# Graph network kernel: preparation of the edge data placed in the same stage as the first tables

**Profile.** The page is one execution under the profiler, slowest core; times in us unless marked ns, Lnnn a source line. Parts: engine busy times, 40 slices in busy tenths (PEclk is TensorE's granted clock), DMA queues, the critical chain, the costliest instruction groups (busy, mean ns, idle before and its releaser), DMA issues.

```text
span 4002.1 us, 100845 instructions
## 1 busy us (share of the span) xinstructions
PE 3330.2 (83%) x22515; PEld 2781.0 (69%) x22515; DVE 2945.3 (74%) x8830; ACT 1702.2 (43%) x3949; POOL 2750.0 (69%) x3022
## 2 busy tenths in 40 slices
PE   6899995999978888788888788888788887888885
PEld 4889895999766666566666566666566665666663
DVE  3566667788857777777777677777677777677786
ACT  3344443555424444434444344444344444344444
POOL 1777773677557777667777577777577776677774
PEclk8899997999889999899999899999899999999997
DMA  4899993999445555445555355555355554455553
GB/s 132 292 300 309 303 310 124 305 330 329 160 122 157 157 155 155 121 151 157 157 157 157 117 158 158 157 157 158 115 157 157 157 157 123 150 156 157 157 157 97
DMA packets 392919, 718.87 MB, mean 180 GB/s; under 512 B 69166, under 2 KB 205308, under 8 KB 392713
## 3 DMA queue, kind: packets, MB, share of 16 engines
q0 software_dynamic: 120992, 330.73, 28.8%
q1 hardware_dynamic: 241065, 304.71, 24.7%
q10 hardware_dynamic: 30784, 82.59, 5.3%
HBM read 609.56 MB, written 108.20 MB: 179 GB/s over the span
## 4 chain that ended last, share of the span: by engine, by line
DMA 24%; POOL 12%; DVE 11%; issue 10%; PE 8%; DVEq 4%; ACT 2%; ACTq 0%; POOLq 0%
DMA xg<-gcn_table,src_idx 24%; POOL xg L1137 12%; DVE ring_a L1283 5%; PE ps L1172 3%; PE ps L1155 3%; DVE sums_den L1300 2%; DVEq L203 2%; PE ps L1163 2%; DVE S L1274 1%; ACT ring_b L1207 1%; DVE sums_den L1326 1%; PE ps L1181 1%; DVEq L1300 0%; DVEq L1274 0%; ACT xg L1222 0%
## 5 line engine op out<-in xcount | busy, mean ns | idle before, releaser
L1137 POOL DMA_INDIRECT xg<-gcn_table,src_idx x2080 | 1976.6, 950 | 713.2 <-issue 428.9
L1172 PEld LDWEIGHTS ps<-S,ring_b 128*128 128x128 f32 x8320 | 1153.8, 192 | 903.4 <-ACT ring_b L1207 546.3
L1207 ACT ACTIVATE ring_b<-ring_a,dinv_src 128x256 f32<-128x256 f32 x2080 | 1056.4, 508 | 1621.7 <-DVE ring_a L1283 1620.8
L1172 PE MATMUL ps<-S,ring_b 128*128 128x128 f32 x8320 | 1386.4, 290 | 421.5 <-ACT ring_b L1207 328.2
L1163 PE MATMUL ps<-conv,attr_in 128*128 128x256 f32 x4160 | 1252.9, 384 | 2.6 <-DVE bwd_max L1260 2.6
L1283 DVE TENSOR_TENSOR ring_a<-ps,xg 128x256 f32<-128x256 f32 x2080 | 875.9, 421 | 300.2 <-DMA xg<-gcn_table,src_idx 279.5
L1300 DVE TENSOR_TENSOR sums_den<-sums_den,ps 128x256 f32 x2080 | 860.3, 414 | 187.1 <-PE ps L1172 178.1
L1163 PEld LDWEIGHTS ps<-conv,attr_in 128*128 128x128 f32 x4160 | 637.4, 193 | 5.4 <-DVE bwd_max L1260 4.6
L1274 DVE TENSOR_SCALAR S<-iota_f,dst_rel 128x128 f32<-128x128 f32 x2080 | 632.2, 304 | 5.3 <-PE ps L1172 0.2
L793 POOL TENSOR_TENSOR xg<-xg,ex_rows 128x256 f32<-128x256 f32 x416 | 243.2, 616 | 132.7 <-DMA xg<-x_l_stash 116.0
L561 PE MATMUL ps<-conv,sums_den 128*128 128x128 f32 x1664 | 316.5, 286 | 0.0
(11 more groups left out here) (199 smaller groups left out, 3111.3 us busy)
## 6 DMA issues: line engine op xcount, KB each, us to landing
attr_in<-attr_T SPq DMA_DIRECT2D x520, 256.0 KB, 2.9
sums_den<-xr_table SPq DMA_DIRECT2D x416, 128.0 KB
xg<-x_l_stash SPq DMA_DIRECT2D x104, 512.0 KB, 5.5
xg<-gcn_table,src_idx POOLq DMA_INDIRECT x2080
x_l_stash<-xg ACTq DMA_DIRECT2D x52, 512.0 KB
x_l_stash<-sums_den ACTq DMA_DIRECT2D x52, 512.0 KB
attr_T<-attr_out ACTq DMA_DIRECT2D x104, 256.0 KB, 5.1
attr_in<-in_edge_attr SPq DMA_DIRECT2D x78, 256.0 KB, 5.8
```

Of the source, the lines that this page charges most:

```text
L1137: pool.indirect_dma_start(xgd[:, c, :] if l else xg[:, c, :], None, gcn_table if l else gcn0_table, bass.IndirectOffsetOnAxis(ap=src_idx[: ...
L1172: last = nc.tensor.matmul(o[:, a * P:a * P + P], ring_b[:, c % RING, a * P:a * P + P], S[:, c % RING, :], start=True, stop=True)
L1207: nc.scalar.activation(ring_b[:, c % RING, :], ring_a[:, c % RING, :], ACT.Relu, scale=dinv_src[:, ds(k * NC + c, 1)]).then_inc(c_msg, 1)
```

**Old kernel.**

| | before |
|---|---|
| time, median of 3 executions | 4000.12 us (3997.02 to 4005.15) |
| the profiled execution: its time / its span | 4003.8 us / 4002.1 us |
| mean granted TensorE clock | 0.954 |
| busy over the span: PE / DVE / POOL / ACT | 83% / 74% / 69% / 43% |
| 13 to 73 us (table loop): busy PE / DVE / ACT / POOL | 55.93 / 17.91 / 31.11 / 11.83 us |
| 73 to 104 us: busy PE / DVE / ACT / POOL | 5.39 / 18.18 / 2.54 / 2.00 us |
| 104 to 150 us: busy PE / DVE / ACT / POOL | 37.15 / 20.92 / 13.99 / 35.17 us |

**Computes.**

```python
x_l = (x @ W_l + b_l).reshape(n, H, C)        # n = 3125, H * C = 256
x_r = (x @ W_r + b_r).reshape(n, H, C)
x_j = x_l[src]
g = leaky_relu(x_r[dst] + x_j, 0.2)
alpha = einsum('ehc,hc->eh', g, att) + log(edge_weight)[:, None]
amax = segment_max(alpha, dst)                # then softmax over the edges of each target
out = segment_sum(x_j * alpha[..., None], dst) + bias
x = layernorm(x + out)
for l in range(5):                            # W, root, We, be, gamma, beta of layer l
    xl = h @ W[l] + b[l]
    msg = norm * relu(xl[row] + edge_attr @ We[l] + be[l])
    conv = segment_add(msg, col) + relu(xl + root[l]) / deg[:, None]
    h = act(batchnorm(conv)) + h
```

**Patch.** The second and third blocks become one. The table loop is unrolled in Python over 25 tiles, without the padding tile; the last 128 rows of `xr_table` are stored from the last tile's slot. ACT makes one copy per tile, into `hT`, and the products read their left side from there. The rings of x tiles and of finished rows have four slots (the finished rows lie in `attr_in`). The steps of the third block stand between the tiles on each engine; the loads of rows go ahead of those of parameters; 16 loads of targets for the borders stand between the table stores; POOL and not DVE blanks their buffer. The comparison of targets is made in two halves. The diff, cut to its core:

```diff
-        gw_in, gx_in = sem("gw_in"), [sem(f"gx_in{q}") for q in range(2)]
-        gx_T, gx_copy, gt_mm, gt_row = [ring_sem(n, 2) for n in ("gx_T", "gx_copy", "gt_mm", "gt_row")]
-        gt_out = [ring_sem(f"gt_out{q}", 32) for q in range(2)]
+        gw_in, gx_in = sem("gw_in"), [sem(f"gx_in{q}") for q in range(RING)]
+        gx_T, gx_copy, gt_mm, gt_row = [sem(n) for n in ("gx_T", "gx_copy", "gt_mm", "gt_row")]
+        gt_out = [sem(f"gt_out{q}") for q in range(RING)]
...
             @block.vector
             def _(dve):
-                nc.vector.memset(ring_a[:], 0.0)
+                nc.vector.memset(ring_b[:, 0, :], 0.0)
 
                 nc.vector.memset(rows_i[0:RB, SROW:SROW + 512], NTILE * P + P - 1)
                 nc.vector.memset(rows_i[0:RB, DROW:DROW + 512], FAR)
                 nc.vector.memset(rows_f[0:RB, WROW:WROW + 512], 1.0)
-                nc.vector.memset(chunk_dst, -1)
-
-
+
...
+        def x_tile(t):
+
+            return ring_a[:, t % RING, :] if t < TT - 1 else ring_b[:, 0, :]
+
+        xlr = attr_in[:].rearrange("p g j e -> p (g j e)").rearrange("p (s n) -> p s n", s=RING)
...
-                def store(j, q):
-                    sp.wait_ge(gt_row, of(2 * j + q, 2))
-                    rows = ds((2 * j + q) * P, P)
-                    sp.dma_start(x_l_rows[rows, :], stage[:, q, 0:D]).then_inc(gt_out[q], 16)
-                    sp.dma_start(xr_table[rows, :], stage[:, q, D:2 * D]).then_inc(gt_out[q], 16)
-
-                with sp.Fori(0, JT) as j:
-                    for q in range(2):
-                        store(j, q)
-                for q in range(2):
-                    sp.wait_ge(gt_out[q], 32 * (JT + 1))
...
+                sp.wait_ge(chunk_blank, 1)
+                for t in range(TT):
+                    if t < NC:
+                        first, end = max(0, t * CH - 1), min(E, t * CH + CH + 1)
+                        col = first - (t * CH - 1)
+                        sp.dma_start(chunk_dst[t::NC, col:col + end - first],
+                                     dst[first:end].rearrange("(a e) -> a e", a=1).to_broadcast([H, end - first])
+                                     ).then_inc(chunk_in, 16)
+                    sp.wait_ge(gt_row, t + 1)
+                    sp.dma_start(x_l_rows[t * P:t * P + P, :], xlr[:, t % RING, 0:D]).then_inc(gt_out[t % RING], 16)
+                    sp.dma_start(xr_table[t * P:t * P + P, :], xlr[:, t % RING, D:2 * D]).then_inc(gt_out[t % RING], 16)
+                sp.dma_start(xr_table[TT * P:NP, :], xlr[:, (TT - 1) % RING, D:2 * D]).then_inc(gt_out[TT % RING], 16)
+                for q in range(RING):
+                    sp.wait_ge(gt_out[q], 32 * -(-(TT - q) // RING) + (16 if q == TT % RING else 0))
 
...
-                def load(j, q, rows=P):
-                    pool.wait_ge(gx_T, reuse(2 * j + q))
-                    pool.dma_start(ring_a[0:rows, q, :], x[ds((2 * j + q) * P, rows), :]).then_inc(gx_in[q], 16)
-
-                with pool.Fori(0, JT - 1) as j:
-                    for q in range(2):
-                        load(j, q)
-                load(JT - 1, 0, N - N // P * P)
+                for t in range(TT):
+                    if t >= RING:
+                        pool.wait_ge(gx_T, t - RING + 1)
+                    rows = P if t < TT - 1 else x_last
+                    pool.dma_start(x_tile(t)[0:rows, :], x[t * P:t * P + rows, :]).then_inc(gx_in[t % RING], 16)
+                    if t == RING - 1:
+                        nc.gpsimd.memset(chunk_dst, -1).then_inc(chunk_blank, 1)
+                        nc.gpsimd.memset(hT[:, :, TT * P:NP], 0.0)
...
-                pe.wait_ge(gw_in, 64)
...
-                def turn(j, q):
-
-                    pe.wait_ge(gx_in[q], 16 * (j + 1))
+                def turn(t):
+                    pe.wait_ge(gx_in[t % RING], 16 * (t // RING + 1))
+                    if t >= 2:
...
-                def products(j, q):
-                    pe.wait_ge(gx_copy, of(2 * j + q, 2))
-                    pe.wait_ge(gt_row, reuse(2 * j + q))
+                def products(t):
+                    pe.wait_ge(gx_copy, t + 1)
+                    if t >= 2:
+                        pe.wait_ge(gt_row, t - 1)
                     for i, w in enumerate((wA, wB)):
                         for a in range(HALVES):
-                            last = nc.tensor.matmul(ps[2 + q][:, i * D:i * D + D], tiles[:, q, a, :], w[:, a, :],
+                            last = nc.tensor.matmul(ps[2 + t % 2][:, i * D:i * D + D], hT[:, a, t * P:t * P + P], w[:, a, :],
                                                     start=(a == 0), stop=(a == HALVES - 1))
                     last.then_inc(gt_mm, 1)
...
-                turn(0, 0)
-                with pe.Fori(0, JT - 1) as j:
-                    turn(j, 1)
-                    products(j, 0)
-                    turn(j + 1, 0)
-                    products(j, 1)
-                products(JT - 1, 0)
-                products(JT - 1, 1)
+                turn(0)
+                pe.wait_ge(gw_in, 64)
+                for t in range(TT):
+                    if t + 1 < TT:
+                        turn(t + 1)
+                    products(t)
+                    if t == 3:
+                        pe.wait_ge(rows_float, 1)
+                        for i, col in enumerate((SROW, DROW, WROW)):
...
+                        last.then_inc(rows_T, 1)
+                    if t == 9:
+                        pe.wait_ge(base_done, 1)
+                        nc.tensor.matmul(ps[7][:, P - 32:P - 32 + NT], ones[0:1, :], base_f[:], start=True,
+                                         stop=True).then_inc(base_b, 1)
...
-                def copies(j, q):
-                    act.wait_ge(gx_T, of(2 * j + q, 2))
-                    act.wait_ge(gt_mm, reuse(2 * j + q))
-                    nc.scalar.copy(tiles[:, q, :, :], ps[q][:, 0:D].rearrange("p (a n) -> p a n", a=HALVES))
-                    nc.scalar.copy(hT[:, :, ds((2 * j + q) * P, P)],
-                                   ps[q][:, 0:D].rearrange("p (a n) -> p a n", a=HALVES)).then_inc(gx_copy, 1)
-
-                with act.Fori(0, JT - 1) as j:
-                    copies(j, 0)
-                    copies(j, 1)
-                copies(JT - 1, 0)
-                act.wait_ge(gt_mm, reuse(2 * JT - 1))
-                nc.scalar.memzero(hT[:, :, (NTILE - 1) * P:NTILE * P])
-                nc.scalar.memzero(tiles[:, 1, :, :]).then_inc(gx_copy, 1)
+                for t in range(TT):
+                    act.wait_ge(gx_T, t + 1)
+                    nc.scalar.copy(hT[:, :, t * P:t * P + P],
+                                   ps[t % 2][:, 0:D].rearrange("p (a n) -> p a n", a=HALVES)).then_inc(gx_copy, 1)
+                act.wait_ge(scaled_w, 1)
+                nc.scalar.activation(log_w[:], log_w[:], ACT.Ln).then_inc(log_done, 1)
...
-                dve.wait_ge(gw_in, 64)
                 both = rowbias[:].rearrange("p i d -> p (i d)")
-                with dve.Fori(0, JT) as j:
-                    for q in range(2):
-                        dve.wait_ge(gt_mm, of(2 * j + q, 2))
-                        dve.wait_ge(gt_out[q], 32 * (j + 1))
-                        nc.vector.tensor_tensor(stage[:, q, :], ps[2 + q][:], both, ALU.add).then_inc(gt_row, 1)
-
-
-        with nc.Block() as block:
-            @block.sync
-            def _(sp):
-                for c in range(NC):
-                    first, end = max(0, c * CH - 1), min(E, c * CH + CH + 1)
-                    col = first - (c * CH - 1)
-                    sp.dma_start(chunk_dst[c::NC, col:col + end - first],
-                                 dst[first:end].rearrange("(a e) -> a e", a=1).to_broadcast([H, end - first])
-                                 ).then_inc(chunk_in, 16)
-
...
+                def rows(t):
+                    dve.wait_ge(gt_mm, t + 1)
+                    if t >= RING:
+                        dve.wait_ge(gt_out[t % RING], 32 * (t // RING))
+                    nc.vector.tensor_tensor(xlr[:, t % RING, :], ps[2 + t % 2][:], both, ALU.add).then_inc(gt_row, 1)
...
+                dve.wait_ge(gw_in, 64)
+                rows(0)
+                rows(1)
+                dve.wait_ge(rows_in, 16 * (9 + len(PRM)))
+                nc.vector.tensor_copy(rows_f[0:RB, SROW:SROW + 512], rows_i[0:RB, SROW:SROW + 512])
+                nc.vector.tensor_copy(rows_f[0:RB, DROW:DROW + 512],
+                                      rows_i[0:RB, DROW:DROW + 512]).then_inc(rows_float, 1)
+                rows(2)
+                nc.vector.tensor_copy(iota_f[:], iota_i[:])
+                rows(3)
+                rows(4)
                 dve.wait_ge(rows_T, 1)
                 nc.vector.tensor_copy(kc(dst_rel[:]), from_ps(1))
                 link(nc.vector.tensor_scalar(kc(base_f[:]), from_ps(1, 1), float(N - 1), None, ALU.min))
+                rows(5)
+                link(nc.vector.tensor_copy(prm[:], ps[7][:, 0:NPRM]))
```

(108 more changed lines are left out.)

**Forecast.** TensorE was taken to bound the table loop: start at 11 us, tiles 57.6, PE extras 4, waiting 1 to 2, tail 3.5 put the first gather near 77.5 us, 24 us earlier. Forecast 3976 us, range 3966 to 3985.

**Outcome.** The edit saved 0.78% of the run time.

| | before | after |
|---|---|---|
| median time | 4002.57 us (4 executions) | 3969.85 us (4; 3968.2 to 3972.01) |
| the profiled execution: its time / its span | 4003.8 / 4002.1 us | 3968.2 / 3966.4 us |
| mean granted clock of PE | 0.954 | 0.958 |
| first product of the table loop | 13.97 us | 10.67 us |
| last store of a table tile issued | 73.83 us | 66.17 us |

The ratio of after to before is 0.9922, with a 95% interval of 0.9907 to 0.9936. That is 25.6 to 37.2 us of 4002.57, faster and clear of the noise. One execution of the kernel before, among those beside two of the experiments further down, took 5146.24 us at a granted clock of 0.571 and is left out of every comparison. The first gather starts 101.56 - 69.69 = 31.87 us earlier.

What follows compares the result with a forecast made beforehand.

Steps and rivals of the forecast that it cites:

- the stage could run under a table loop bound by the tensor engine: Edge-data stage behind the table loop: its table-independent work fits under the loop, DVE carrying 36 us beside 60 us of PE.
- The sum: Opening through table loop to the next stage: first gather near 77.5 us and not at 101.56, 24 us less.
- First product at 11 us instead of 13.97: Opening stage: DVE loses its last work, a memset of 2.83 us, so the first product starts at about 11 us.
- 25 tiles at 2.3 us, 57.6 us: Table loop: 25 tiles without the padding tile, at the old loop's 2.3 us each, make 57.6 us, ending at 68.6.
- 4 us of transposes and base product on PE: Inside the table loop: PE takes over transposes and base product, at most 5.4 us, less at full clock: 4 us.
- 1 to 2 us of waiting for the rows: Inside the table loop: PE and DVE wait 1 to 2 us for the last load of rows, issued some 3 us earlier.
- 3.5 us from the last tile's store to the first gather: Behind the table loop: the last store's landing, DVE's tail and one barrier take some 3.5 us.
- Nothing behind it changed: From the first gather on: no change, since the next stage begins with an idle PE and its own loads as before.
- The way to end slower: Table loop: border loads queued with table stores delay DVE and PE, 4 us per tile, kernel 4018 us; chance of slower 0.02.

**Why the prediction was right, and where a term was off.**

**The main cause.** The kernel is faster because the preparation of the edge data no longer stands between the tables and the gathers. Put back into a stage of its own, it made the first gather start at 90.13 us instead of 69.69 us, and the kernel took 3998.36 us, where the kernel before took 4008.8 us on the same chip. So of the 31.87 us by which the change moved the first gather, 20.4 come from running the preparation under the table loop and 11.4 from the rest: the first product starts 3.2 us earlier, the loop takes 8.9 us less (a padding tile fewer and a faster pace), and 0.7 us are lost again in the separate stage. Within that stage one chain sets the length: 16 loads of edge targets, issued over 9.8 us, and the comparison behind them. With that chain alone left behind the tables, the first gather started at 92.96 us. The prediction had said that the stage could run under a table loop bound by the tensor engine, with 36 us of work on DVE, and that held: DVE carries 31.18 us in the 56 us of the loop and 1.84 in the 4 us behind it.

**The sum.** It was made of five terms.

- First product at 11 us instead of 13.97: measured 10.67. The number held, the reason was half of it. The prediction gave the whole gain to the shorter opening (a 2.83 us memset taken off DVE). That let POOL start the x loads at 3.76 us and not at 8.37, but they landed at 9.52 us and not at 11.12, only 1.6 us earlier. The other 1.7 us came from ACT: its first table load had stood behind the first transposes (11.89 us) and now runs at 3.23 us, while x is on its way, and one copy fewer stands ahead of the product. With ACT's loop rolled again and one copy, the product came 1.4 us later after the transposes than in the changed kernel; with two copies and no rolled loop, 0.3 us later. That the number came so near was partly luck: in the seven profiles with the new opening the first transposes, which wait for x, started anywhere from 7.09 to 10.71 us.
- 25 tiles at 2.3 us, 57.6 us: this is the term that was mis-sized. With the preparation taken out again, the loop ran from 10.73 us to its last tile's store at 61.73 us, 51.0 us or 2.04 us per tile. The prediction took the old loop's pace for PE's own work. But PE was held once per turn of two tiles: a table load of 1.28 us behind the wait for the transposes, with two copies behind it. With load and both copies put back, a turn took 4.32 us; unrolled it takes 3.90 us, before it took 4.38. Over 12 turns the difference of 0.48 us makes 5.8 us, of which that run gives back 0.42 us per turn. The 12 loads stood in the trace of the kernel before.
- 4 us of transposes and base product on PE, 1 to 2 us of waiting for the rows: measured together 4.4 us (the last tile's store at 66.17 us with the overlap, 61.73 without), but otherwise made up. The two turns with the transposes and the base product were 1.9 and 1.0 us longer than a plain turn, and only some 0.2 us of that was PE waiting for the rows; DVE waited for them, 2.35 us. The start of the loop, ahead of the transposes, lost 0.7 us for a reason that is open. The last 0.9 us are a wait that the sum did not have: a pass of the border comparison on DVE, 1.88 us long, held the bias of a tile and with it PE. From the last tile's transposes to its store it took 5.91 us, and 4.96 and 4.95 us in the two kernels with the comparison behind the loop. The 12 transposes took 1.29 us at a granted clock of 1.00; in the separate stage of the kernel before they had taken 2.34 us at 0.50.
- 3.5 us from the last tile's store to the first gather: measured 3.52 us.
- Nothing behind it changed: the first gather moved by 31.87 us and the medians differ by 32.7 us, so this held to within a microsecond.

Together the sum gave a first gather near 77.5 us, and it came at 69.69; of these 7.8 us, 6.6 are the loop's pace. The time of 3969.85 us lies in the range of 3966 to 3985, 6 us below the likeliest value of 3976 and near its lower end. The mechanism was right; the range was wide enough for a term that was 6.6 us too large.

**The way to end slower** was border loads in the queue of the table stores, holding the tiles at 4 us each. It did not come: in the middle of the loop two tiles take 3.90 us with border loads between their stores (44.67 to 48.57 us), and 3.90 us in the kernel with the separate stage (41.19 to 45.09 us), which has no border loads there.

**What is not from the change.** The next stage, gathers and scores, is the same code in every kernel here. From its first gather to POOL's first memset in the stage behind it, it took 552.6 us in the profile before, 547.3 after, and 550.0, 546.4, 548.8, 553.8, 553.3 and 550.1 in the profiles of the six other kernels. The 5.4 us by which it seems shorter after the change lie inside that spread. Why it varies is open. The four kernels with a single execution are therefore judged by their turns and their first gather alone.

**What to carry to other kernels.**

A stage that waits for its own loads is worth what its longest chain is worth, not what its instructions sum to: move that chain first, and expect nothing from the others until it is gone. A loop's pace is the engine's own pace only if it is nowhere held in a turn; a share of 93% busy hid 0.48 us per turn of two tiles. Work put under a loop on an idle engine can still hold the busy one, if a single pass is long: DVE was busy 31.18 of 56 us, and one pass of 1.88 us still cost PE 0.9 us. In a rolled loop, look for a table load in each turn, and at which side of the turn's wait it stands: ahead of it the same load cost nothing in a steady turn, behind it 0.14 us per turn with one copy and 0.42 us with two.

**What the runs showed of the hardware.**

Whether a load of ACT's table costs time depended on its place in the order of ACT's instructions, and that went with the kind of the copy behind it. With a copy at a fixed address and one wait, the wait sat on the copy and the load ran ahead of it (43.64 us, 0.86 us before the transposes began). With an address from a register, or with two waits, an instruction ahead of the load carried the wait for the transposes. Each of these orders is seen in one or two kernels here. Where the data were ready, the instruction behind a load started 1.28 to 1.30 us after the load's start, so nothing was added to its 1.28 us; that holds for the logarithm behind its load too (61.06 and 62.36 us in the changed kernel).

An earlier start of a transfer did not bring its data earlier by as much, nor by a steady amount. The x loads took 2.75 us from the first issue to the first transposes in the kernel before. Issued 4.6 us earlier, by the same code in seven kernels, they took 3.3 to 7.0 us (5.8 in the changed kernel). Weight loads and loads of rows were under way at that time; no run shows whether they are the reason.
